# Edge-stage loads of a two-layer graph kernel: issued by GpSimd between its gathers instead of by SyncE

## The edit

SyncE keeps the loads of the start, the stores of the node tables and of the output. Every load of the edge stages is issued by GpSimd: for groups 0 and 1 ahead of their gathers, and from then on inside a group's gathers, behind the third of them, for the group before (coefficients for the group two before). The waits on which the loads depend move with them, and so do the waits at the start of a layer (the stored tables); the further passes are unrolled there as the gathers are.

```diff
@@ -451,90 +451,15 @@
                 sp.wait_ge(p_set, u + 1)
                 sp.dma_start(table[:, unit(u), :], p_rows[:, unit(u)].rearrange("p m a k -> p m (a k)")).then_inc(p_stored, 16)
-            def edge_loads(n):
-                L = layers[n]
...
-                def load_coefs(g):
-                    wait(sp, L.Z_set, g.order() * 2 - 4)
-                    sp.nop().then_inc(L.load_go, 1)
-                    sp.dma_start(coef0[:, g.b, 0:g.nj, :], edge[:, tiles(g), :]).then_inc(L.coef_in[g.b], 16)
-                def load_q(g):
-                    wait(sp, L.block_set, g.tiles_before(n, -1))
-                    sp.nop().then_inc(L.load_go, 1)
-                    sp.dma_start(q_b[:, g.b], q_short[bass.ds(g.s * NPM * P, NPM * P)].rearrange("(i e) -> i e", e=P)
-                                 .partition_broadcast(P)).then_inc(L.q_in[g.b], 16)
-                def load_rows(g):
-                    b, ne = g.b, g.nj * P
-                    edges = slice(FULL * GE, EPAD) if g.tail else bass.ds(g.s * GE, GE)
-                    wait(sp, L.apart_set, (g.order() - 2) * NSUB)
-                    sp.nop().then_inc(L.load_go, 1)
-                    sp.dma_start(rows_b[0:NREL, b, 0:ne], typ_short[edges].partition_broadcast(NREL)).then_inc(L.rows_in[b], 16)
-                    sp.dma_start(rows_b[NREL:P, b, 0:ne], dst_short[edges].partition_broadcast(WS)).then_inc(L.rows_in[b], 16)
-                def load_pwin(g):
-                    wait(sp, L.ex_done, g.order() - 2)
-                    sp.nop().then_inc(L.load_go, 1)
-                    for i in range(NSUB):
-                        base = sp.value_load(sub_bases[0:1, bass.ds(g.s, 1), i], min_val=0, max_val=NPAD)
-                        sp.dma_start(att_tab[NREL:P, g.b, i, :, 0:KA],
-                                     p_table[bass.ds(base, WS), :].rearrange("p (a k) -> p a k", k=KA)).then_inc(L.pwin_in[g.b], 16)
-                def early(g, groups):
-                    return isinstance(g.s, int) and isinstance(g.k, int) and g.s < groups
-                def loads(g):
-                    pass_started(g)
-                    if not g.tail:
-                        load_q(g)
-                    if n == 0:
-                        load_coefs(g)
-                    else:
-                        if not early(g, 2):
-                            load_rows(g)
-                        load_pwin(g)
-                if n == 1:
-                    sp.wait_ge(short_stored, 32)
-                    for t in range(2):
-                        load_rows(Group(0, t, 0))
-                    for u in range(NU):
-                        store_p(u)
-                    sp.wait_ge(p_stored, 16 * NU)
-                    sp.wait_ge(pad_done, 16)
-                    sp.wait_ge(tab_rel_set, 1)
-                all_passes(sp, lambda k: over_steps(sp, k, lambda gs: loads(gs[0]), 0, look_beyond))
             for c in range(NCH):
                 store_h(0, c)
             sp.wait_ge(q_rows_set, 1)
             sp.dma_start(q_short.rearrange("(c p e) -> p c e", p=PS, e=P), q_rows.rearrange("p (c e) -> p c e", e=P))\
               .then_inc(q_stored, 16)
-            sp.wait_ge(q_stored, 16)
-            sp.wait_ge(span_set, 4)
-            edge_loads(0)
             for c in range(NCH):
                 store_h(1, c)
-            edge_loads(1)
+            for u in range(NU):
+                store_p(u)
             left = N - (P - 1) * M
             rows = out[0:(P - 1) * M, :].rearrange("(p m) f -> p m f", m=M)
@@ -557,13 +482,64 @@
             def edge_gathers(n):
                 L = layers[n]
-                def gather(g):
+                def load_coefs(g):
+                    if n == 0:
+                        wait(pool, L.Z_set, g.order() * 2 - 4)
+                        pool.nop().then_inc(L.load_go, 1)
+                        tiles = slice(g.s * J, g.s * J + g.nj)
+                        pool.dma_start(coef0[:, g.b, 0:g.nj, :], edge[:, tiles, :]).then_inc(L.coef_in[g.b], 16)
+                def load_q(g):
+                    wait(pool, L.block_set, g.tiles_before(n, -1))
+                    pool.nop().then_inc(L.load_go, 1)
+                    pool.dma_start(q_b[:, g.b], q_short[g.s * NPM * P:(g.s + 1) * NPM * P].rearrange("(i e) -> i e", e=P)
+                                   .partition_broadcast(P)).then_inc(L.q_in[g.b], 16)
+                def load_rows(g):
+                    b, ne = g.b, g.nj * P
+                    edges = slice(g.s * GE, g.s * GE + ne)
+                    wait(pool, L.apart_set, (g.order() - 2) * NSUB)
+                    pool.nop().then_inc(L.load_go, 1)
+                    pool.dma_start(rows_b[0:NREL, b, 0:ne], typ_short[edges].partition_broadcast(NREL)).then_inc(L.rows_in[b], 16)
+                    pool.dma_start(rows_b[NREL:P, b, 0:ne], dst_short[edges].partition_broadcast(WS)).then_inc(L.rows_in[b], 16)
+                def load_pwin(g):
+                    wait(pool, L.ex_done, g.order() - 2)
+                    pool.nop().then_inc(L.load_go, 1)
+                    for i in range(NSUB):
+                        base = pool.value_load(sub_bases[0:1, bass.ds(g.s, 1), i], min_val=0, max_val=NPAD)
+                        pool.dma_start(att_tab[NREL:P, g.b, i, :, 0:KA],
+                                       p_table[bass.ds(base, WS), :].rearrange("p (a k) -> p a k", k=KA)).then_inc(L.pwin_in[g.b], 16)
+                def loads_of_step(s, k):
+                    of, coefs_of = (s, s) if s < 2 else (s - 1, s - 2)
+                    if s < 2 or s >= 3:
+                        g = Group(0, of, k)
+                        if not g.tail:
+                            load_q(g)
+                        if n == 1:
+                            load_rows(g)
+                            load_pwin(g)
+                    if coefs_of < NG and (s < 2 or s >= 4):
+                        load_coefs(Group(0, coefs_of, k))
+                def gather(g, k):
                     wait(pool, L.summed, g.order() - 4)
                     pool.nop().then_inc(L.gather_go, 1)
+                    if g.s < 2:
+                        loads_of_step(g.s, k)
                     for t in range(g.s * J, g.s * J + g.gathered_tiles(n)):
                         pool.indirect_dma_start(
                             xg[:, g.q, t - g.s * J, :], None, h_table[n],
                             bass.IndirectOffsetOnAxis(ap=idx[:, t:t + 1], axis=0)).then_inc(L.gathered[g.q], 16)
+                        if g.s >= 2 and t == g.s * J + 2:
+                            loads_of_step(g.s, k)
                 def one_pass(k):
                     if not isinstance(k, int):
@@ -572,11 +548,14 @@
                         pool.nop().then_inc(L.gather_go, 1)
                         pool.inc_swdge_sem(L.gathered, [16 * gathers_of_pass(n, q) for q in range(4)], mode="sub")
                         pool.nop().then_inc(L.recounted, 1)
+                        pool.wait_ge(L.moved_on, k * (2 + 2 * n))
                     too_far = None
                     for s in range(NG):
                         if s == LOOP[0] * TWELVE and isinstance(k, int):
                             too_far = look_beyond(pool)
-                        gather(Group(0, s, k))
+                        gather(Group(0, s, k), k)
+                    loads_of_step(NG, k)
+                    load_coefs(Group(0, NG - 1, k))
                     return too_far
                 all_passes(pool, one_pass)
@@ -585,6 +564,14 @@
             pool.wait_ge(idx_in, 16)
             for n in range(2):
+                if n == 0:
+                    pool.wait_ge(q_stored, 16)
+                    pool.wait_ge(span_max_set, 3)
+                else:
+                    pool.wait_ge(short_stored, 32)
+                    pool.wait_ge(p_stored, 16 * NU)
+                    pool.wait_ge(pad_done, 16)
+                    pool.wait_ge(tab_rel_set, 1)
                 pool.wait_ge(h_stored[n], 16 * NCH)
                 edge_gathers(n)
```

More of the change, by code:

```diff
@@ L452, in store_p @@
                 sp.dma_start(table[:, unit(u), :], p_rows[:, unit(u)].rearrange("p m a k -> p m (a k)")).then_inc(p_stored, 16)
-            def edge_loads(n):
-                L = layers[n]
[L457 to L463, removed]
-                        sp.nop().then_inc(L.load_go, 1)
-                        sp.wait_ge(L.moved_on, g.k * (2 + 2 * n))
-                        sp.nop().then_inc(L.load_go, 1)
-                def load_coefs(g):
-                    wait(sp, L.Z_set, g.order() * 2 - 4)
-                    sp.nop().then_inc(L.load_go, 1)
-                    sp.dma_start(coef0[:, g.b, 0:g.nj, :], edge[:, tiles(g), :]).then_inc(L.coef_in[g.b], 16)
-                def load_q(g):
-                    wait(sp, L.block_set, g.tiles_before(n, -1))
-                    sp.nop().then_inc(L.load_go, 1)
-                    sp.dma_start(q_b[:, g.b], q_short[bass.ds(g.s * NPM * P, NPM * P)].rearrange("(i e) -> i e", e=P)
```

(37 more changed lines are left out.)

## The program it belongs to

```python
h = jnp.maximum(_layernorm(x), 0.0)
x = x + _L0_gnn_ref(h, edge_index, edge_weight1, edge_attr_3, edge_attr_5, W)
h = jnp.maximum(_layernorm(x), 0.0)
x = x + _L1_gnn_ref(h, weight, w_comp, self_loop_weight, A1_w, A1_b, A2_w, A2_b, rel_emb, src, dst, edge_type)

# _L0_gnn_ref: for each combination (le, ln, lo) of irreps
base = jnp.einsum('ijk,ei,emj->emk', CG[le, ln, lo], sh[le], feats[ln])   # feats: h[src]
msg[lo] = msg[lo] + jnp.einsum('io,eik->eok', W[idx], base)
# ... then segment_sum over dst

# _L1_gnn_ref
x = h[src]; y = h[dst]
c = w_comp[etype]
msg = jnp.einsum('eb,ebo->eo', c, jnp.einsum('ei,bio->ebo', x, weight))
x_hat = x @ A1_w.T + A1_b
y_hat = y @ A2_w.T + A2_b + rel_emb[etype]
a = jnp.tanh(jax.nn.relu(jnp.sum(x_hat * y_hat, axis=-1) / scale))
nei = jax.ops.segment_sum(a[:, None] * msg, dst, num_segments=N)
# plus h[src[last_e]] @ self_loop_weight for nodes that have edges, then relu
```

## Where the time went without the edit

| | us |
|---|---|
| median of 3 runs | 3134.74 (3134.43 to 3136.41) |
| span of the profiled execution | 4585.1 |
| TensorE (PE) busy in the profile | 3547.1 (77%) |
| TensorE weight load (PEld) busy | 3028.1 (66%) |
| VectorE (DVE) busy | 2643.6 (58%) |
| ScalarE (ACT) busy | 1086.1 (24%) |
| GpSimd (POOL) busy | 2308.6 (50%) |
| mean granted clock of TensorE | 0.851 |

### Profiler output for the unedited kernel

How to read it: one execution, slowest core, us unless ns; L and a number is a source line. 1 busy time by engine, 2 the same in 40 slices (tenths; PEclk the granted TensorE clock), 3 DMA queues, 4 the chain that set the end, 5 groups by cost and what they waited for, 6 DMA issues and landing times.

```text
span 4585.1 us, 106735 instructions
## 1 busy us (share of the span) xinstructions
PE 3547.1 (77%) x41254; PEld 3028.1 (66%) x41254; DVE 2643.6 (58%) x3863; ACT 1086.1 (24%) x2563; POOL 2308.6 (50%) x2427
## 2 busy tenths in 40 slices
PE   3788888888888888886677777777777777777777
PEld 2677777777777777776566666666666666666666
DVE  5455555555555555555455556665556565655565
ACT  1111111111111111113233333333333333333333
POOL 5555555555555555553444444554445445445542
PEclk9899988888888989887788888888888888888887
DMA  3111111111111111111122222222222222222221
GB/s 103 21 22 20 20 21 20 20 20 21 21 20 20 21 21 20 20 21 54 36 37 37 39 41 37 38 41 38 38 37 40 39 38 41 38 37 37 41 38 36
DMA packets 216602, 150.08 MB, mean 33 GB/s; under 512 B 121048, under 2 KB 197255, under 8 KB 216073
## 3 DMA queue, kind: packets, MB, share of 16 engines
q0 software_dynamic: 77504, 39.84, 9.1%
q1 hardware_dynamic: 137992, 100.77, 8.8%
q10 hardware_dynamic: 576, 2.40, 0.1%
HBM read 134.57 MB, written 8.22 MB: 31 GB/s over the span
## 4 chain that ended last, share of the span: by engine, by line
PE 37%; issue 14%; another core or an unknown queue 1%; DVE 1%; ACT 1%; ACTq 0%; DVEq 0%
PE ps L636 20%; PE ps L717 7%; PE ps L649 5%; PE ps L675 2%; PE ps L699 1%; PE ps L687 1%; ACT p_left L846 0%; PE ps L599 0%; DVE room L1095 0%; DVE room L1010 0%; DVE p_left L1006 0%; ACT p_left L886 0%; DVE row_var L969 0%; DVE xg L1038 0%
## 5 line engine op out<-in xcount | busy, mean ns | idle before, releaser
L564 POOL DMA_INDIRECT xg<-h_table,idx x2422 | 2297.8, 949 | 2217.3 <-PE ps L717 1472.1
L636 PE MATMUL ps<-h,blocks 128*128 128x448 f32 x9856 | 2306.9, 391 | 44.4 <-DVE blocks L1024 34.4
L636 PEld LDWEIGHTS ps<-h,blocks 128*128 128x128 f32 x9856 | 1957.5, 203 | 262.2 <-issue 69.1
L1024 DVE TENSOR_TENSOR blocks<-scratch,ps 128x896 fp32r<-128x896 int16 x704 | 761.3, 1082 | 896.5 <-remote 875.1
L717 PE MATMUL ps<-room,xg 128*32 128x39 f32 (+2 forms) x21882 | 665.4, 259 | 289.5 <-issue 284.5
L717 PEld LDWEIGHTS ps<-room,xg 128*32 128x32 f32 x21882 | 547.9, 142 | 413.1 <-issue 397.3
L1033 DVE SCALAR_TENSOR_TENSOR scratch<-ramp_sb,scratch,ps 128x448 f32<-128x448 f32 x704 | 476.6, 677 | 552.0 <-remote 272.8
L649 PE MATMUL ps<-att_tab,p_left 128*128 128x49 bf16 x4689 | 260.2, 198 | 554.5 <-issue 552.3
L1095 DVE TENSOR_TENSOR room<-coef,ps 128x702 f32<-128x702 f32 (+1 forms) x522 | 606.7, 1204 | 4.9 <-DVE ps L1044 0.2
L649 PEld LDWEIGHTS ps<-att_tab,p_left 128*128 128x128 bf16 x4689 | 198.7, 105 | 610.7 <-issue 609.8
L1038 DVE TENSOR_REDUCE xg<-scratch 128x32 f32<-128x448 f32 x704 | 436.7, 620 | 25.7
(11 more groups left out here) (108 smaller groups left out, 1122.3 us busy)
## 6 DMA issues: line engine op xcount, KB each, us to landing
xg<-h_table,idx POOLq DMA_INDIRECT x2422
rows_b<-typ_short SPq DMA_DIRECT2D x130, 258.0 KB
scratch<-q_short SPq DMA_DIRECT2D x260, 96.0 KB
rows_b<-dst_short SPq DMA_DIRECT2D x130, 126.0 KB
coef<-in_edge_dram SPq DMA_DIRECT2D x130, 54.0 KB
att_tab<-p_table SPq DMA_DIRECT2D x393, 8.1 KB
p_table<-room SPq DMA_DIRECT2D x8, 297.0 KB
X<-in_x_dram SPq DMA_DIRECT2D x7, 224.0 KB, 4.4
```

The lines of the kernel that those rows point to most:

```text
L564: pool.indirect_dma_start(xg[:, g.q, t - g.s * J, :], None, h_table[n], bass.IndirectOffsetOnAxis(ap=idx[:, t:t + 1], axis=0)).then_inc(L. ...
L636: last = pe.matmul(found_ps[b], blocks[:, b, c, :], h_2[:, a, c], start=(c == 0 and a == 0), stop=(c == NCH - 1 and a == 1))
L1024: dve.tensor_tensor(blocks[:, b], q_b[:, g.b, i, :].unsqueeze(1).broadcast_to([P, NCH, P]), block_ps.unsqueeze(2).broadcast_to([P, NCH, P] ...
```

## Forecast, written ahead of the run

GpSimd was taken to have little room, with TensorE at about the same pace. 225 us outside, 1455 us for layer one and 2025 us for layer two gave 3705 us, lowered to 3650 us for cheaper issues; range 3270 to 4080.

## Measured

Change in run time: +22.4%.

The kernel after the change takes 3838.91 us (3838.59 to 3839.21, 4 runs) against 3135.5 us (3134.43 to 3136.41, 4 runs): a ratio of 1.2244, 95% interval 1.2227 to 1.2262, or 703 us more.

What follows compares the result with a forecast made beforehand.

Steps and rivals of the forecast that it cites:

- GpSimd is full and TensorE holds about the same pace: Before the change: GpSimd occupied for 2300 to 2910 of about 2910 us; TensorE's lookups alone busy for 2307 us.
- the spacing of the gathers: Edge stages, timed runs: real cadence of GpSimd's gathers between 0.95 and 1.2 us, not the profile's 1.25 us.
- 225 us outside the edge stages: Time outside the two edge stages, some 225 us, added to the stages in the forecast sum.
- the room in the first layer: First layer: 1442 items on GpSimd need 1370 us, within today's stage of roughly 1455 us.
- the price of a plain load: Loads issued by GpSimd: built in software as a gather is, so estimated at a gather's 0.95 us each.
- the sum of 3705 us: Whole kernel: 225 us outside, 1455 us for layer one and 2025 us for layer two.
- the 55 us that were taken off for cheaper loads: Whole kernel: some issues will be cheaper than a gather, so 3650 us is taken instead of 3705 us.
- figure for a plain load of 0.6 us: Alternative case for loads on GpSimd: at 0.6 us a plain load the kernel takes about 3330 us.
- The strongest way to the other side: Loads cost GpSimd about 0.1 us, SyncE's in-order waits stop delaying later loads: about 3110 us; faster had chance 0.08.

## Review

### Why the prediction was right, and where two of its steps missed

**What happened.** The main cause of the slowdown is that GpSimd's instruction stream was already full, and 1046 loads of about 0.6 us each were put into it. The kernel went from 3135.5 to 3838.91 us, 703 us more; 3650 us were predicted, in a range from 3270 to 4080 us. With 1040 fills of a spare row on GpSimd instead of the loads, at 0.5 to 0.6 us each, and all loads left on SyncE, it took 3685.41 us, 551 us more, about what the wider spacing of the gathers in that trace adds up to (566 us). In the trace after the change GpSimd is idle before its gathers for 736.9 us in all, and 720.5 us of it are the 0.30 us that stand ahead of nearly every one. The Trainium skill, page "DMA: Bandwidth & Descriptors", section "Issuing engine by pattern", gives simple loads to Sync and indirect ones to GPSIMD. The measured times agree with it: 3135.5 us that way, 3838.91 us with the simple loads on GpSimd too.

The sum by the traces: the first gather starts at 46.9 us instead of 26.1, 21 us more, as it stands behind loads that wait for their table; the first layer's gathers run from 46.87 to 1682.48 us, 161 us above 1180 spacings of 1.25 us; the turn to the second layer costs 24 us, its gathers 473 us and the end 19 us, each against the run in which only the first layer's loads were moved. That is 698 of the 703 us.

**Right: GpSimd is full and TensorE holds about the same pace.** The prediction read this from the gathers' count and spacing and the measured time, against the profile before, in which GpSimd seemed to idle for half the time. With one gather fewer in each group the kernel before fell only to 3097.32 us, 37 us less, with TensorE busy for 1399 of 1400 us in the first layer. So before the change the two were within about 37 us of each other: work added to GpSimd was paid (551 us for fills that come to 566), and work taken from it was not repaid (37 us of 260 x 1.25 = 325). In the kernel after the change the same cut gave 319 of 325 us (3519.56 against 3838.91 us): GpSimd alone sets the pace.

**Missed: the spacing of the gathers, and with it the room in the first layer.** The prediction put 225 us outside the edge stages, concluded that a gather in the timed runs takes at most 1.2 us, and summed the first layer at the bare 0.95 us, so that 261 more issues fitted into its 1455 us for nothing. The spacing is 1.25 us where the profile agrees with the timed runs too: with only the first layer's loads on GpSimd, 1240 spacings of the second layer take 1550 us. What was too large was the time outside, because the gathers run ahead of the stage. The profile before has the first gather, the last of the first layer and the first of the second layer at these times:

```profile
26.07 2.32 POOL L564 DMA_INDIRECT xg<-h_table,idx  x1 [14.68 <-DMA h_table<-p_left]
...
2083.34 0.95 POOL L564 DMA_INDIRECT xg<-h_table,idx  x1 [0.30 <-issue]
2140.26 1.22 POOL L564 DMA_INDIRECT xg<-h_table,idx  x1 [55.98 <-DMA h_table<-H]
```

So 26 us stand ahead of the gathers and 57 us between the layers, and in the run with only the first layer's loads moved 39 us behind the last. 26 + 2420 x 1.25 + 57 + 39 is 3147 us, 0.4% above the time of the kernel before; with the 32 us between the layers and the 36 us at the end that the run with fills shows it is 3119 us, 0.5% below. The first layer therefore had no room: with its loads alone on GpSimd the kernel took 3324.66 us, 190 us more, where the step made it 0.

**Missed: the price of a plain load.** It was estimated at a gather's 0.95 us, plus 0.05 us for each item of the second layer. Measured are 0.58 us a load in the first layer and 0.60 us in the second, the register loads of 393 of them included. It is less than a gather on both counts: 0.6 us against 0.95 us of work, and the loads of a group follow each other with no gap, while a gather behind a load or another gather has 0.30 us ahead of it (0.16 us behind a fill). The Trainium skill, page "DMA: Bandwidth & Descriptors", section "SWDGE vs HWDGE vs iDMA", says that descriptors of DMAs issued from GpSimd are computed by code that runs on it, and the trace bears out that a plain load takes GpSimd's own time, 0.59 to 0.65 us in the mean by the load's line. Its section "Anatomy of one DMA — SWDGE (gpsimd) path" calls the generation of descriptors small and variable, and here the measurement decides: on a full engine 1046 loads come to some 620 us.

**How the misses add up.** In the second layer they cancel: its 2026 items were summed to 2025 us, and the gathers with the loads among them take 2023 us, made up of 1240 x 1.25 = 1550 us and some 473 us for the loads. In the first layer they don't: 1636 us against 1455 us. Outside the two, 179 us stand against 225. So the time is 181 - 2 - 46 = 133 us above the sum of 3705 us, and the 55 us that were taken off for cheaper loads make it 189 us above the 3650 us predicted.

That the number came within 5% is therefore in part luck: a load priced too high paid for gathers priced too low. The prediction's own figure for a plain load of 0.6 us, the price that was measured, is 3330 us, 509 us too little. The gap of 0.30 us ahead of each gather, which it left out, is what the load's price had to stand in for. What was right without luck is that GpSimd had next to no room and that the time grows by what is put into it.

**The strongest way to the other side** was that a plain load costs GpSimd only 0.1 us and that SyncE's in-order waits were holding loads back. The first is refuted by the 0.58 to 0.60 us a load in the timeline after the change. Against the second speaks the run in which only the first layer's loads were moved: its second layer, with all loads on SyncE, has its gathers 1.25 us apart from the first to the last, so no late load held the gathers back there. In the run with fills, too, with all loads on SyncE in both layers, the gathers wait for nothing but the stored tables.

**What a reader of the profile after could take for the cause.** VectorE waits 936.4 us for the indices (DMA scratch<-q_short). In the run with fills, whose loads are SyncE's, 14.1 us of idle time stand before the same instruction, and it was still 551 us slower than the kernel before. (The stretched profile before has 875.1 us there, put down to another core or an unknown queue.) The wait is a consequence: the indices of a group are issued behind GpSimd's third gather of the next, so whoever is ahead of GpSimd waits there. When 260 gathers are left out of the kernel after the change, the load instructions and their order stay, 319 us go, and the wait falls to 513.5 us. VectorE's lines, with fills and then with the 260 gathers left out:

```profile
L1036 DVE TENSOR_TENSOR blocks<-scratch,ps 128x896 fp32r<-128x896 int16 x704 | 760.0, 1080 | 14.1 <-issue 10.0
...
L1014 DVE TENSOR_TENSOR blocks<-scratch,ps 128x896 fp32r<-128x896 int16 x704 | 761.5, 1082 | 519.3 <-DMA scratch<-q_short 513.5 <-issue 1.8
```

### What to carry to other kernels

Price an issue by the engine that makes it, in spacing and not in busy time: the gathers here are 0.95 us of work and 1.25 us of GpSimd's order, and an engine that shows 76% busy (1058 of 1400 us) was full. Here GpSimd and TensorE were balanced to about 1%: work moved onto GpSimd cost nearly its full length, and work taken off gave back next to nothing (37 of 325 us). Work moved onto TensorE was not tried. Check first whether the profiled span agrees with the timed runs; where it does not, take counts and spacings from the profile, not its idle times. If the sum then comes out above the measured time, doubt the estimate of what lies outside before the spacing.

### What the runs showed of the hardware that was not expected

The profile of the kernel before was 46% longer than its timed runs (4585.1 against 3134.74 us), while that of the kernel with fills, with the same matmuls and the same loads on SyncE, was not stretched at all (3683.2 against 3685.41 us). In the stretched one TensorE's attention lookups were preceded by 552.3 us of idle time put down to issue; with fills, 13.0 us stand before them. The lines of the two, the profile before first:

```profile
L649 PE MATMUL ps<-att_tab,p_left 128*128 128x49 bf16 x4689 | 260.2, 198 | 554.5 <-issue 552.3
...
L661 PE MATMUL ps<-att_tab,p_left 128*128 128x49 bf16 x4689 | 143.0, 185 | 13.0 <-DVE coef L1088 12.8
```

The loads make far fewer packets when GpSimd issues them: SyncE's queue had 137992 packets for 100.77 MB with them and 7804 for 13.47 MB without, while the software queue went only from 77504 packets to 121376 for the same 87 MB. No run tests whether that matters for time; it did not keep the kernel from slowing down.

TensorE, waiting more, was granted less. In a stretch of the second layer the granted clock was 1.00 with only the first layer's loads moved, where TensorE was busy for 97% of the time, 0.90 with the fills and SyncE's loads (82%), and 0.89 in the kernel after the change (81%); in the latter's first layer it was 0.99. The windows with fills and after the change (window, its us, busy us of PE, PEld, DVE, ACT, POOL with counts, granted clock, DMA share, GB/s):

```profile
1700.00:3600.00 1900.00, 1563.11 (x23309) 1326.95 (x23309) 1354.57 (x1949) 776.47 (x1765) 1519.63 (x1932) 0.90 0.25 47
...
1800.00:3700.00 1900.00, 1531.83 (x22381) 1305.83 (x22382) 1313.99 (x1880) 766.94 (x1704) 1547.30 (x1892) 0.89 0.24 45
```

After the change TensorE was busy there for 1532 of 1900 us while GpSimd issued without a pause, so the lower clock fell into time in which it was not the engine that set the pace.
